# Fewer, larger DMAs for the rows of z1, and the third piece of the triples on both halves of TensorE's columns

## The chip, the core and the metric

The kernel runs on one core of one Trainium2 chip. The metric is the device time of one execution in microseconds (us), less being better. TensorE (PE) does matrix products into PSUM, ScalarE (ACT) and VectorE (DVE) compute and copy, GpSimd (POOL) issues the gathers from the embedding tables, and SyncE (SP) issues most of the other DMAs. Each engine works through its own list of instructions in order and meets the others at semaphores.

## The reference, cut to what matters

The batch has 2048 samples and 26 fields. Each field looks up a row of 32 numbers in its table; two layers of a compressed interaction network follow, summed over the 32 numbers, and then a tower of three dense layers.

```python
e = jnp.stack([tbl_0[ids[:, 0]], ..., tbl_25[ids[:, 25]]], axis=1)      # 2048 x 26 x 32
def _cin_layer(x_prev, x0, W, b):
    return jnp.einsum('bik,bjk,hij->bhk', x_prev, x0, W) + b[None, :, None]
x1 = _cin_layer(e, e, W1, b1)                                           # 128 maps
x2 = _cin_layer(x1, e, W2, b2)                                          # 128 maps
z = jnp.sum(jnp.concatenate([x1, x2], axis=1), axis=-1)                 # 2048 x 256
h = jnp.concatenate([z, dense_ctx], axis=1)
h = jnp.maximum(h @ W_top1 + b_top1, 0.0)                               # 272 -> 512
h = jnp.maximum(h @ W_top2 + b_top2, 0.0)                               # 512 -> 256
y = h @ W_top3
```

Because of the sum over the 32 numbers, the half of z from x1 (z1) needs only sums of products of two fields, and the half from x2 (z2) only sums of products of three (triples), each times a weight that is folded together once.

## The kernel before, in words

The samples go in 16 tiles of 128. Per tile `t`:

- **Gather.** POOL issues 18 indirect DMAs (L416) for the 18 larger tables, up to five tiles ahead of their use (`gathered` has five buffers). The 8 small tables are looked up by PE with one-hot matrices that DVE builds (`one_hots`, L430; `pick_rows`, L917, 40 and 36 matmuls; `place_rows`, L567).
- **Transpose and products.** DVE turns the rows round (`transposed`, L579): a partition is then one of the 32 numbers of one of four blocks of 32 samples, and index r (0 to 31) is the sample within its block. `products` (L606 to L625) fills `prod[h]` with the products of two fields, for 16 values of r (a half h = 0, 1): 192 columns, which are three pieces of 64. ACT builds `bd` (`diagonal`, L769), the fields of the tile as a block diagonal.
- **Triples** (L904, `triples(t, g)`). A group g is 8 values of r; there are four a tile, two in each half h. For each r and each piece there are two matmuls, one on either half `u` of PE's rows (64 partitions), each 64 columns of products against 64 columns of `bd`. A piece's results stand in 64 partitions of PSUM, which are the half of PE's columns that it uses: piece 0 in partitions 0 to 63 of `ps_t[0]`, piece 1 in 64 to 127 of it, piece 2 (the third) in 0 to 63 of `ps_t[1]`. A group is 48 matmuls, and the profile shows two records of each (x96). Of the 48, each of the two quarters of PE in the first column half gets 16, each of the two in the second gets 8.
- **Copies** (L730, `triples_out(t, g)`). After each group ACT copies it out of PSUM into `tt` with nine instructions: five for the first two pieces, four for the third. A next group waits in PE until they are done (`t_copied`), since there is one buffer.
- **Moves** (L377, `move_gx(t)`). When all four groups of the tile are copied, SP issues 33 DMAs within SBUF that put single sums of pairs into rows: 13 of 9 rows each and 5 of one row into `gx` (part of the tile `late`), 13 of 4 rows each and two more (9 and 4 partitions of 5 rows) into `tt`. SP also issues, tile by tile, the spread of the one-hot indices (L339) and the store of the results (L381).
- **z2** (L933) is 29 matmuls of 128 by 128 with the folded weights; from the 17th (`MOVED_FROM`) on they need the moved rows, as does **z1** (L943, three matmuls). Then come the dense layers: `top1` (L955 to L958), `top2` (L967), `top3` (L974), with ACT's `z_out`, `h1_out`, `h2_out`, `y_out` between.

The order on PE is written out by hand, one stage for each s from 2 to 15: group 0 of tile s, a lookup, `top1(s-2)`, group 1, `top2(s-2)`, 8 pieces of z2(s-1), group 2, 8 pieces, a lookup, group 3, `top3(s-2)`, 13 pieces of z2(s-1), z1(s-1). ACT and DVE have written-out orders that match it. Before stage 2 lie tiles 0 and 1 and the folding of the weights; after stage 15 the rest of z2(15) and the last dense layers.

Of the kernel before, what the change touches and what calls it, by code (L numbers as in the profile page):

```python
# [32 lines left out]
HALF = FIELDS // 2  # L33
# [69 lines left out]


# [5 lines left out]
ARRAYS = [(0, 0), (0, 1), (1, 0), (2, 0), (2, 1), (1, 1)]  # L110
# [3 lines left out]
MOVES = 2 * HALF + NLONE + 2  # L114
# [42 lines left out]
def build(nc, ap, tables, out):  # L157
# [3 lines left out]
    with ctx:  # L161
# [147 lines left out]
        t_done, t_copied = sem("t_done"), sem("t_copied")  # L309
# [36 lines left out]
        def _(sp):  # L346
# [75 lines left out]
        def _(dve):  # L422
# [173 lines left out]
            def products(t, h, n):  # L596
# [127 lines left out]
        def _(act):  # L724
# [36 lines left out]
            def diagonal(t, i):  # L761
                p = t % 2
                if i == 0:

                    wait(act, t_done, GROUPS * (t - 1))
                    act.wait_ge(et_done, 3 * t + 3)
                    act.wait_ge(s_side, 1)
# [5 lines left out]
            def triples_out(t, g):  # L773
                p = t % 2
                if g == 0:

                    wait(act, z_done, t - 1)
                act.wait_ge(t_done, GROUPS * t + g + 1)
# [11 lines left out]
                for n, row, rows, at, s0, c0, count in parts:  # L790
                    last = copy(
                        tt[p][at:at + rows, s0:s0 + count, :].rearrange("p s (q r) -> p s q r", q=QUADS)[:, :, :, samples],
                        ps_t[n][row:row + rows, :, :].rearrange("p q (r s) -> p s q r", s=COLS)[
                            :, c0:c0 + count, :, :])
                last.then_inc(t_copied, 1)
# [35 lines left out]
            for g in range(GROUPS):  # L831
                triples_out(0, g)
            for i in range(SIDE):
                diagonal(1, i)
            for g in range(GPH):
                triples_out(1, g)
# [15 lines left out]
            for g in range(GPH, GROUPS):  # L852
                triples_out(1, g)
# [3 lines left out]
            for s in range(2, TILES):  # L857
                z_out(s - 2)
                triples_out(s, 0)
                h1_out(s - 2)  # L860
                triples_out(s, 1)
                h2_out(s - 2)
                triples_out(s, 2)
# [3 lines left out]
                triples_out(s, 3)  # L867
# [17 lines left out]
        def _(pe):  # L885
# [7 lines left out]
            def triples(t, g):  # L893
# [313 lines left out]
```

## Time and profile before

| what | value |
|---|---|
| time, median of 3 runs | 567.65 us (561.66, 567.65, 576.43) |
| the profiled execution | 565.78 us, its span 563.8 us |
| PE matmul busy | 459.0 us (81%) |
| DVE busy | 340.6 us (60%) |
| ACT busy | 324.4 us (58%) |
| POOL busy | 297.6 us (53%), over after 389 us |
| mean granted TensorE clock | 0.915 |

"Busy" counts instructions that run on an engine; the issuing of DMAs is not in it, so SP, which only issues, has no row. An engine's list runs in order, so its share of busy time says nothing about where a stretch of the span is lost: that is read from the stretch itself, by the wait that ends last in it. The rows further down give, for timelines, the start in us, how long the group of instructions took, engine, line, operation, tiles and count, and in brackets the idle time ahead of it with what ended that.

### The profile page before, as it was taken

The page shows a single profiled execution, that of the slowest core. Times are in us where ns is not written, and L with a number is a line of the kernel's source. Part 1 is how long each engine was busy: PE and PEld are TensorE (multiplying, and loading weights), DVE is VectorE, ACT ScalarE, POOL GpSimd, SP SyncE. Part 2 cuts the span into 40 slices and gives each one's busy share as a digit, 9 for nine tenths or more (in the row PEclk, how much of TensorE's full clock was granted, in tenths as well). Part 3 has the DMA queues.
Part 4 walks back from the last instruction along what each step waited for, and adds up shares of the span by engine and source line. Part 5 has one row for each costly group of instructions (what it writes and reads, how often), then busy time and mean ns, then how long its engine had stood idle before and what let it go on. Part 6 is the DMA issues. An engine that isn't in the chain of part 4 may idle for free.

```text
span 563.8 us, 21872 instructions
## 1 busy us (share of the span) xinstructions
PE 459.0 (81%) x9121; PEld 419.0 (74%) x9121; DVE 340.6 (60%) x1514; ACT 324.4 (58%) x868; POOL 297.6 (53%) x295
## 2 busy tenths in 40 slices
PE   3946526928998989989989999998979997987647
PEld 2636525827987888978888888888969996987646
DVE  7868698550786666666664747684865676640000
ACT  2844536342465667756767575766666774687312
POOL 6877877777777777777777777774000000000000
PEclk9995766957899999989998999999999997999788
DMA  8500000311110211011101111111010000000000
GB/s 332 170 15 15 10 14 13 116 34 20 36 20 18 40 19 39 21 39 20 38 19 38 19 38 21 40 19 34 9 26 7 26 8 9 7 6 8 7 5 1
DMA packets 23875, 19.42 MB, mean 34 GB/s; under 512 B 10721, under 2 KB 22401, under 8 KB 23649
## 3 DMA queue, kind: packets, MB, share of 16 engines
q1 hardware_dynamic: 13824, 11.82, 6.8%
q0 software_dynamic: 9216, 4.74, 4.9%
q8 instruction: 71, 1.16, 0.9%
q10 hardware_dynamic: 736, 1.47, 0.8%
q14 instruction: 28, 0.22, 0.1%
HBM read 16.00 MB, written 0.04 MB: 28 GB/s over the span
## 4 chain that ended last, share of the span: by engine, by line
PE 47%; SPq 19%; ACT 18%; issue 6%; POOL 3%; DMA 3%; DVE 3%; DVEq 0%; ACTq 0%
PE ps_t L904 24%; SPq L377 19%; ACT tt L730 16%; PE ps_z L933 11%; PE ps_s L917 4%; POOL gathered L416 3%; DMA tt<-tt 2%; PE ps L967 2%; PE ps_z L943 1%; PE ps L957 1%; ACT w2t L769 1%; PE ps L958 1%; DVE prod L619 1%; DVE prod L625 1%; PE ps L974 1%
## 5 line engine op out<-in xcount | busy, mean ns | idle before, releaser
L416 POOL DMA_INDIRECT gathered<-in_tbl,idx_all x288 | 296.8, 1031 | 90.3 <-issue 87.5
L730 ACT ACTIVATE tt<-ps_t 32x96 f32<-32x96 f32 (+6 forms) x592 | 228.4, 386 | 145.0 <-PE ps_t L904 125.3
L933 PE MATMUL ps_z<-tt,cw 128*128 128x128 f32 x928 | 128.9, 300 | 33.4 <-DMA tt<-tt 32.6
L933 PEld LDWEIGHTS ps_z<-tt,cw 128*128 128x128 f32 x928 | 121.1, 212 | 39.5 <-DMA tt<-tt 35.2
L567 DVE TENSOR_REDUCE gathered<-ps_s 128x128 f32<-128x384 f32 x32 | 17.8, 557 | 146.1 <-PE ps_s L917 110.5
L904 PE MATMUL ps_t<-w2t,prod 64*64 64x64 f32 x3072 | 80.2, 234 | 25.9 <-ACT tt L730 11.5
L904 PE MATMUL ps_t<-bd,prod 64*64 64x64 f32 x3072 | 81.4, 237 | 24.1 <-ACT tt L730 14.7
L904 PEld LDWEIGHTS ps_t<-bd,prod 64*64 64x64 f32 x3072 | 73.0, 141 | 33.0 <-issue 16.8
L904 PEld LDWEIGHTS ps_t<-w2t,prod 64*64 64x64 f32 x3072 | 71.6, 139 | 34.2 <-ACT tt L730 11.5
L619 DVE TENSOR_TENSOR prod<-et,ps_e 128x16 f32<-128x16 f32 (+3 forms) x832 | 94.4, 190 | 0.0
L625 DVE TENSOR_TENSOR prod<-et,ps_e 128x256 f32<-128x256 f32 (+4 forms) x224 | 80.7, 418 | 1.1
L917 PE MATMUL ps_s<-hot_table,one_hot 125*128 125x96 bf16 x1216 | 60.9, 209 | 4.9 <-DVE gathered L567 2.8
L430 DVE TENSOR_SCALAR one_hot<-ids_b,row_no 125x1024 bf16<-125x1024 f16 x160 | 64.0, 473 | 0.1
L917 PEld LDWEIGHTS ps_s<-hot_table,one_hot 125*128 125x128 bf16 x1216 | 56.0, 100 | 9.0 <-issue 6.9
L579 DVE STREAM_TRANSPOSE et<-gathered 128x416 f32<-128x416 f32 x32 | 28.7, 900 | 4.5 <-DMA gathered<-in_tbl,idx_all 4.2
L730 ACT ACTIVATE late<-ps_z 128x128 f32<-128x128 f32 (+2 forms) x24 | 6.1, 267 | 42.9 <-PE ps_z L943 40.2
L967 PE MATMUL ps<-late 128*128 128x128 f32 x240 | 30.6, 281 | 0.0
L967 PEld LDWEIGHTS ps<-late 128*128 128x128 f32 x240 | 27.9, 192 | 0.9
L957 PE MATMUL ps<-late 128*128 128x128 f32 x120 | 27.7, 313 | 0.1
L958 PE MATMUL ps<-late 128*128 128x128 f32 x120 | 24.2, 285 | 0.0
L606 DVE COPY ps_e<-et 128x208 f32<-128x208 f32 x64 | 23.6, 368 | 0.2
L811 ACT ACTIVATE late<-ps,small 128x128 f32<-128x128 f32 x60 | 17.2, 369 | 7.4 <-PE ps L958 7.2
(114 smaller groups left out, 301.6 us busy)
## 6 DMA issues: line engine op xcount, KB each, us to landing
gathered<-in_tbl,idx_all POOLq DMA_INDIRECT x288
ids_b<-hot_ids SPq DMA_DIRECT2D x14, 256.0 KB
late<-tt SPq DMA_DIRECT2D x208, 4.5 KB
tt<-tt SPq DMA_DIRECT2D x208, 2.0 KB
w2t<-in_w2t SPq DMA_DIRECT2D x2, 832.0 KB, 12.9
tt<-in_hot SPq DMA_DIRECT2D x1, 1280.0 KB, 13.1
late<-tt SPq DMA_DIRECT2D x80, 0.5 KB
late<-in_wt ACTq DMA_DIRECT2D x2, 512.0 KB
```

The lines of the kernel that those rows point to most:

```text
L377: sp.dma_start(to, of).then_inc(gx_ready[p], 16)
L416: pool.indirect_dma_start(out=gathered[:, b, f * DIM:(f + 1) * DIM], out_offset=None, in_=tables[f], in_offset=bass.IndirectOffsetOnAxis(a ...
L430: last = nc.vector.tensor_scalar(one_hot[0:HOT_P, c, :, :].rearrange("p j s -> p (j s)").rearrange("p (i s) -> p i s", i=2), ids_b[t % 2][ ...
L619: return nc.vector.tensor_tensor(prod[h][:, :, at:at + count], e[:, :, f0 + p0:f0 + q + 1], e_ps[:, :, f0 + q:f0 + q + 1].broadcast_to([P, ...
L625: nc.vector.tensor_tensor(prod[h][:, :, at:at + ny * nx].rearrange("p r (y x) -> p r y x", x=nx), e[:, :, f0 + p0:f0 + p1].unsqueeze(2).br ...
L730: return nc.scalar.activation(dst, src, ACT.Copy)
L904: last = nc.tensor.matmul(ps_t[piece // 2][first:first + PIECE, u * SIDE:(u + 1) * SIDE, j * COLS:(j + 1) * COLS], prod[h][rows, r - h * H ...
L917: last = nc.tensor.matmul(ps_s[:, jj * PARTS * DIM:(jj + 1) * PARTS * DIM], one_hot[0:HOT_P, c, j, :], hot_table[:, j, c, :, :].rearrange( ...
L933: nc.tensor.matmul(z2_ps, cw[:, c, :], tt[p][:, pieces[c][1], :], start=(i == 0), stop=(i == N_PIECES - 1))
L957: nc.tensor.matmul(ps_1[:, cols], wt1[:, 0, cols], z[:, 0, :], start=False, stop=False)
L958: last = nc.tensor.matmul(ps_1[:, cols], wt1[:, 1, cols], z[:, 1, :], start=False, stop=True)
L967: last = nc.tensor.matmul(ps_2[:, m * P:(m + 1) * P], wt2[:, c, m * P:(m + 1) * P], h1[:, c, :], start=(c == 0), stop=(c == M1 - 1))
```

## The change

Three things change together.

1. `move_gx` issues 5 DMAs in place of 33: the 13 of nine rows become one of 117 rows, the 13 of four rows become one of 52, the 5 of one row become one of 5; the other two stay. The rows come in another order, for which the weights of z1 are laid out (on the host). The semaphore count `MOVES` follows.
2. In the triples, two values of r are taken together, and the third piece of the odd one goes to the second half of PE's columns, that is to partitions 64 to 127 of `ps_t[1]`. `ps_t[1]` now holds a whole half h (two groups). Each of the four quarters of PE gets 12 of a group's 48 matmuls.
3. ACT copies the first two pieces after each group as before (five instructions), and the third piece once in each half, for 16 values of r: four instructions for the even and four for the odd ones, each of the size of before, writing every second sample (`slice(h * HR + odd, (h + 1) * HR, 2)`). `t_done` and `t_copied` become pairs of semaphores, one for the first two pieces and one for the third; the first is given two matmuls before a group's end. The order on PE in a stage becomes group 0, lookup, group 1, `top1`, 13 pieces of z2, group 2, `top2`, lookup, group 3, `top3`, 16 pieces of z2, z1; on ACT `h1_out`, `diagonal` and `h2_out` shift with it.

```diff
-ARRAYS = [(0, 0), (0, 1), (1, 0), (2, 0), (2, 1), (1, 1)]
+TURN = [(0, 0), (1, 0), (2, 0), (1, 1), (0, 1), (2, 1)]
-MOVES = 2 * HALF + NLONE + 2
+MOVES = 5
...
             def move_gx(t):
                 p, k = t % 2, t // 2
-                sp.wait_ge(t_copied, GROUPS * (t + 1))
+                for n in range(2):
+                    sp.wait_ge(t_copied[n], PARTS_OF[n] * (t + 1))
                 wait(sp, z_done, t - 1)
-                moved = [(gx[p][b * E_LOW:(b + 1) * E_LOW, :], tt[p][0:E_LOW, S_E + b, :]) for b in range(HALF)]
-                moved += [(tt[p][PIECE + b * E_HIGH:PIECE + (b + 1) * E_HIGH, SLOT_ONE[1], :],
-                           tt[p][E_AT:PIECE, S_0 + 1 + b, :]) for b in range(HALF)]
-                moved += [(gx[p][HALF * E_LOW + j:HALF * E_LOW + j + 1, :],
-                           tt[p][ONE_X:ONE_X + 1, S_E + HALF + j, :]) for j in range(NLONE)]
+                moved = [(gx[p][0:E_LOW * HALF, :], tt[p][0:E_LOW, S_E:S_E + HALF, :]),
+                         (tt[p][PIECE:ONE_B_ROWS, SLOT_ONE[1], :], tt[p][E_AT:PIECE, S_0 + 1:S_0 + 1 + HALF, :]),
+                         (gx[p][E_LOW * HALF:GX_ROWS, :], tt[p][ONE_X:ONE_X + 1, S_E + HALF:S_E + HALF + NLONE, :])]
...
+            def first_two_out(t, g):
+                if g == 0:
+                    wait(act, z_done, t - 1)
+                act.wait_ge(t_done[0], PARTS_OF[0] * t + g + 1)
...
+            def third_out(t, h):
+                act.wait_ge(t_done[1], PARTS_OF[1] * t + h + 1)
+                own = C_B + U0 - OWN_FIRST
                 kept = KEPT_AT[1] // BLOCK * BLOCK
+                for odd in range(2):
+                    samples, first = slice(h * HR + odd, (h + 1) * HR, 2), odd * PIECE
+                    for row, rows, at, s0, c0, count in [
+                            (0, PIECE, 0, S_1, 0, HALF + 1),
+                            (kept, BLOCK, 0, S_OWN, own, OWN_SLOTS),
+                            (kept, BLOCK, BLOCK, S_OWN, own + OWN_SLOTS, OWN_SLOTS),
+                            (0, BLOCK, 0, S_E, C_B, HALF + NLONE)]:
+                        last = copy_triples(t, 1, first + row, rows, at, s0, c0, count, samples)
+                last.then_inc(t_copied[1], 1)
...
             for s in range(2, TILES):
                 z_out(s - 2)
-                triples_out(s, 0)
+                first_two_out(s, 0)
+                first_two_out(s, 1)
+                third_out(s, 0)
                 h1_out(s - 2)
-                triples_out(s, 1)
-                h2_out(s - 2)
-                triples_out(s, 2)
+                first_two_out(s, 2)
                 if s < LAST:
                     for i in range(SIDE):
                         diagonal(s + 1, i)
-                triples_out(s, 3)
+                h2_out(s - 2)
+                first_two_out(s, 3)
+                third_out(s, 1)
                 y_out(s - 2)
...
-                wait(pe, t_copied, GROUPS * t + g)
-                for j in range(GR):
-                    r = g * GR + j
-                    for piece, u in ARRAYS:
-                        rows, first = slice(u * ARRAY, (u + 1) * ARRAY), piece % 2 * PIECE
-                        last = nc.tensor.matmul(
-                            ps_t[piece // 2][first:first + PIECE, u * SIDE:(u + 1) * SIDE, j * COLS:(j + 1) * COLS],
-                            prod[h][rows, r - h * HR, PIECE_AT[piece]:PIECE_AT[piece] + PIECE],
-                            bd[p][rows, r, :, :], start=True, stop=True)
-                last.then_inc(t_done, 1)
+                wait(pe, t_copied[0], PARTS_OF[0] * t + g)
+                if g % GPH == 0:
+                    wait(pe, t_copied[1], PARTS_OF[1] * t + h)
+                for j in range(0, GR, 2):
+                    for piece, odd in TURN:
+                        r = g * GR + j + odd
+                        n = piece // 2
+                        first = (odd if n == 1 else piece) * PIECE
+                        c0 = ((r - h * HR) // 2 if n == 1 else j + odd) * COLS
+                        for u in range(QUADS // SIDE):
+                            rows = slice(u * ARRAY, (u + 1) * ARRAY)
+                            last = nc.tensor.matmul(
+                                ps_t[n][first:first + PIECE, u * SIDE:(u + 1) * SIDE, c0:c0 + COLS],
+                                prod[h][rows, r - h * HR, PIECE_AT[piece]:PIECE_AT[piece] + PIECE],
+                                bd[p][rows, r, :, :], start=True, stop=True)
+                        if j == GR - 2 and (piece, odd) == (0, 1):
+                            last.then_inc(t_done[0], 1)
+                if g % GPH == GPH - 1:
+                    last.then_inc(t_done[1], 1)
```

On SP, the part of its list between two spreads of indices, for one tile of the loop, was this (`late` holds `gx`; shapes are partitions by elements):

```order
L339 DMA ids_b<-hot_ids 128x2x512
L377 DMA late<-tt 9x128 x13
L377 DMA tt<-tt 4x128 x13
L377 DMA late<-tt 1x16x8 x5
L377 DMA tt<-tt 9x640
L377 DMA tt<-tt 4x640
L381 DMA out<-y 1x128
```

and is now this:

```order
L344 DMA ids_b<-hot_ids 128x2x512
L381 DMA late<-tt 117x1x128
L381 DMA tt<-tt 52x1x128
L381 DMA late<-tt 5x1x128
L381 DMA tt<-tt 9x640
L381 DMA tt<-tt 4x640
L385 DMA out<-y 1x128
```

The store and the next spread now follow five moves in place of 33.

On ACT, the copies of group 0 and group 1 of a tile, up to those of group 2, with `h1_out` and `h2_out` (L811 and L819 before, L833 and L841 now), were this:

```order
L730 ACTIVATE tt<-ps_t 128x56x8
L730 ACTIVATE tt<-ps_t 64x52x8
L730 ACTIVATE tt<-ps_t 64x56x8
L730 ACTIVATE tt<-ps_t 32x12x8 x4
L730 ACTIVATE tt<-ps_t 32x72x8
L730 ACTIVATE tt<-ps_t 32x20x8
L811 ACTIVATE late<-ps,small 128x128 x4
```

with the same six rows of copies behind it for group 1, and are now this, from group 1 on (group 0 has only the first four rows):

```order
L734 ACTIVATE tt<-ps_t 128x56x8
L734 ACTIVATE tt<-ps_t 64x52x8
L734 ACTIVATE tt<-ps_t 32x12x8 x2
L734 ACTIVATE tt<-ps_t 32x20x8
L734 ACTIVATE tt<-ps_t 64x56x8
L734 ACTIVATE tt<-ps_t 32x12x8 x2
L734 ACTIVATE tt<-ps_t 32x72x8
L734 ACTIVATE tt<-ps_t 64x56x8
L734 ACTIVATE tt<-ps_t 32x12x8 x2
L734 ACTIVATE tt<-ps_t 32x72x8
L833 ACTIVATE late<-ps,small 128x128 x4
```

Nine instructions behind each group have become five behind a half's first group and thirteen behind its second.

On PE, the end of group 1's surroundings in a stage was this (L967 is `top2`, L933 z2, L917 the lookup, L974 `top3`, L904 the triples):

```order
L904 MATMUL ps_t<-bd,prod 64x2x32 x48
L967 MATMUL ps<-late 128x128 x8
L933 MATMUL ps_z<-tt,cw 128x128 x8
L904 MATMUL ps_t<-bd,prod 64x2x32 x48
L933 MATMUL ps_z<-tt,cw 128x128 x8
L917 MATMUL ps_s<-hot_table,one_hot 128x96 x40
L904 MATMUL ps_t<-bd,prod 64x2x32 x48
L974 MATMUL ps<-late,small 1x128 x2
L933 MATMUL ps_z<-tt,cw 128x128 x13
```

and is now this, from the last product of `top1` (L992), which stood ahead of group 1, to z2 (now L967; `top2` is L1001, the lookup L950, `top3` L1008, the triples L933):

```order
L992 MATMUL ps<-late 128x128
L967 MATMUL ps_z<-tt,cw 128x128 x13
L933 MATMUL ps_t<-bd,prod 64x2x32 x48
L1001 MATMUL ps<-late 128x128 x8
L950 MATMUL ps_s<-hot_table,one_hot 128x96 x40
L933 MATMUL ps_t<-bd,prod 64x2x32 x48
L1008 MATMUL ps<-late,small 1x128 x2
L967 MATMUL ps_z<-tt,cw 128x128 x16
```

The work between groups 1 and 2 is now `top1` and 13 pieces of z2, between groups 2 and 3 `top2` and a lookup.

## Rows read from the trace of the kernel before

**Rows 1.** The page's chain that ended last, by line.

```profile
PE ps_t L904 24%; SPq L377 19%; ACT tt L730 16%; PE ps_z L933 11%; PE ps_s L917 4%; POOL gathered L416 3%; DMA tt<-tt 2%; PE ps L967 2%; PE ps_z L943 1%; PE ps L957 1%; ACT w2t L769 1%; PE ps L958 1%; DVE prod L619 1%; DVE prod L625 1%; PE ps L974 1%
```

**Rows 2.** Table by stretch: length, busy PE, PEld, DVE, ACT, POOL, clock, DMA share, GB/s.

```profile
130.83:163.80 32.97, 31.11 (x605) 27.84 (x604) 19.05 (x87) 18.73 (x47) 25.05 (x27) 0.90 0.12 26
...
366.84:395.29 28.45, 25.91 (x566) 23.81 (x565) 19.41 (x90) 18.73 (x47) 16.87 (x17) 1.00 0.13 27
...
424.72:448.63 23.91, 23.88 (x566) 22.66 (x565) 15.70 (x68) 18.73 (x47) 0.00 (x0) 1.00 0.07 18
...
503.04:563.80 60.76, 42.27 (x633) 39.18 (x632) 1.66 (x15) 22.11 (x63) 0.00 (x0) 0.89 0.03 6
```

**Rows 3.** Waits of PE: who waited for whom, us in total, times, longest.

```profile
PE ps_z L933 <- DMA tt<-tt: 32.6, 7, 10.1
PE ps_t L904 <- ACT tt L730: 26.2, 23, 3.7
```

**Rows 4.** Timeline of SP: the last tile's moves, the first 13 and the last two.

```profile
526.27 9.65 SPq L377 DMA_DIRECT2D late<-tt  x13
...
547.29 1.49 SPq L377 DMA_DIRECT2D tt<-tt  x2
```

**Rows 5.** Timelines of PE and SP around two groups of triples.

```profile
108.25 2.13 PE L904 MATMUL ps_t<-w2t,prod 64*64 64x64 f32 x77
...
157.49 2.08 PE L904 MATMUL ps_t<-bd,prod 64*64 64x64 f32 x96
...
110.02 8.18 SPq L377 DMA_DIRECT2D tt<-tt  x13
...
146.38 0.44 SPq L339 DMA_DIRECT2D ids_b<-hot_ids  x1
163.29 3.01 SPq L377 DMA_DIRECT2D late<-tt  x4
```

**Rows 6.** The page's costliest groups: POOL's gathers (busy, mean ns, idle before).

```profile
L416 POOL DMA_INDIRECT gathered<-in_tbl,idx_all x288 | 296.8, 1031 | 90.3 <-issue 87.5
```

**Rows 7.** Timeline of PE in the tile of 424.72 to 448.63.

```profile
424.72 2.08 PE L904 MATMUL ps_t<-bd,prod 64*64 64x64 f32 x96
426.74 1.70 PE L917 MATMUL ps_s<-hot_table,one_hot 125*128 125x96 bf16 x36
...
430.60 2.08 PE L904 MATMUL ps_t<-bd,prod 64*64 64x64 f32 x96
...
434.50 1.95 PE L933 MATMUL ps_z<-tt,cw 128*128 128x128 f32 x16
...
440.38 1.86 PE L917 MATMUL ps_s<-hot_table,one_hot 125*128 125x96 bf16 x40
442.25 2.08 PE L904 MATMUL ps_t<-bd,prod 64*64 64x64 f32 x96
...
444.86 3.17 PE L933 MATMUL ps_z<-tt,cw 128*128 128x128 f32 x26
```

**Rows 8.** Timeline of ACT in the same tile: the nine copies of group 0.

```profile
426.93 3.59 ACT L730 ACTIVATE tt<-ps_t 128x448 f32<-128x448 f32 x9 [1.56 <-PE ps_t L904]
```

**Rows 9.** ACT's groups by shape: count, busy us, mean ns, idle before.

```profile
L730 ACT ACTIVATE tt<-ps_t 32x96 f32<-32x96 f32 x256 | 61.5, 240 | 3.0
L730 ACT ACTIVATE tt<-ps_t 32x576 f32<-32x576 f32 x64 | 41.0, 640 | 0.7
...
L730 ACT ACTIVATE tt<-ps_t 64x448 f32<-64x448 f32 x64 | 34.4, 538 | 0.8
...
L769 ACT ACTIVATE bd<-et,side 128x1024 f32<-128x1024 f32 x16 | 17.5, 1142 | 5.9 <-DVE et L592 5.7
```

**Rows 10.** Timelines of PE and DVE in tiles 0 and 1, ahead of the loop.

```profile
50.07 3.68 PE L904 MATMUL ps_t<-bd,prod 64*64 64x64 f32 x96 [3.69 <-ACT tt L730]
...
69.48 0.56 DVE L567 TENSOR_REDUCE gathered<-ps_s 128x128 f32<-128x384 f32 x1 [4.65 <-PE ps_s L917]
...
124.29 5.92 PE L933 MATMUL ps_z<-tt,cw 128*128 128x128 f32 x26 [10.15 <-DMA tt<-tt]
```

More of the change, by code:

```diff
@@ L308, in build @@
         prod_ready = [sem(f"prod_ready{h}") for h in range(2)]
-        t_done, t_copied = sem("t_done"), sem("t_copied")
+        t_done = [sem(f"t_done{n}") for n in range(2)]
+        t_copied = [sem(f"t_copied{n}") for n in range(2)]
         gx_ready = [sem(f"gx_ready{p}") for p in range(2)]
@@ L771, in diagonal, with copy_triples @@
                     last.then_inc(bd_ready, 1)
-            def triples_out(t, g):
-                p = t % 2
+            def copy_triples(t, n, row, rows, at, s0, c0, count, samples):
+                return copy(
+                    tt[t % 2][at:at + rows, s0:s0 + count, :].rearrange("p s (q r) -> p s q r", q=QUADS)[:, :, :, samples],
+                    ps_t[n][row:row + rows, :, :].rearrange("p q (r s) -> p s q r", s=COLS)[:, c0:c0 + count, :, :])
+            def first_two_out(t, g):
                 if g == 0:
@@ L790, in triples_out @@
[L790 to L795, printed above, removed]
+                for row, rows, at, s0, c0, count in [
+                        (0, P, 0, S_0, C_ONE, HALF + 1), (PIECE, PIECE, PIECE, S_1, 0, HALF),
+                        (0, BLOCK, 2 * BLOCK, S_OWN, own, OWN_SLOTS),
+                        (0, BLOCK, 3 * BLOCK, S_OWN, own + OWN_SLOTS, OWN_SLOTS),
+                        (BLOCK, BLOCK, BLOCK, S_E, C_LONE, NLONE)]:
+                    last = copy_triples(t, 0, row, rows, at, s0, c0, count, samples)
@@ new lines, in first_two_out @@
+                last.then_inc(t_copied[0], 1)
+            def third_out(t, h):
+                act.wait_ge(t_done[1], PARTS_OF[1] * t + h + 1)
+                own = C_B + U0 - OWN_FIRST
+                kept = KEPT_AT[1] // BLOCK * BLOCK
+                for odd in range(2):
+                    samples, first = slice(h * HR + odd, (h + 1) * HR, 2), odd * PIECE
+                    for row, rows, at, s0, c0, count in [
+                            (0, PIECE, 0, S_1, 0, HALF + 1),
[4 more added lines that the diff above has]
+                last.then_inc(t_copied[1], 1)
@@ L797, in z_out, with half_out @@
+            def half_out(t, h):
+                for g in range(h * GPH, (h + 1) * GPH):
+                    first_two_out(t, g)
+                third_out(t, h)
             def z_out(t):
@@ L829, in _ @@
                 diagonal(0, i)
-            for g in range(GROUPS):
-                triples_out(0, g)
+            for h in range(2):
+                half_out(0, h)
             for i in range(SIDE):
                 diagonal(1, i)
-            for g in range(GPH):
-                triples_out(1, g)
+            half_out(1, 0)
             act.wait_ge(s_fold, 4)
@@ L851, in _ @@
             act.dma_start(wt2[:, :, :], ap["wt2"]).then_inc(s_top, 16)
-            for g in range(GPH, GROUPS):
-                triples_out(1, g)
+            half_out(1, 1)
             for i in range(SIDE):
@@ L925, in z2_part @@
                 if lo == 0:
-                    pe.wait_ge(t_copied, GROUPS * (t + 1))
+                    for n in range(2):
+                        pe.wait_ge(t_copied[n], PARTS_OF[n] * (t + 1))
                     wait(pe, z_ready, t)
@@ L1032, in _ @@
                     pick_rows(3, 1)
+                top1(s - 2)
+                z2_part(s - 1, 0, 13)
+                triples(s, 2)
                 top2(s - 2)
-                z2_part(s - 1, 0, MOVED_FROM // 2)
-                triples(s, 2)
-                z2_part(s - 1, MOVED_FROM // 2, MOVED_FROM)
                 if s + 2 < TILES:
```

20 lines of the change are left out of this document (6 added, 14 removed).

## The prediction, made before the changed kernel was run

> **What bounds the kernel now.** I read the chain of waits first [rows 1]. Three things share it: the triples on PE (24%), SP's moves (19%) and ACT's copies out of PSUM (16%). The change touches all three, so the shares do not tell which ends last where. The table by stretch does [rows 2]. Its rows run from the first triples of one tile to those of the next. In the tile from 424.72 PE works 23.88 of 23.91 us: there PE alone is the bound. The 13 tiles from 130.83 to 503.04 take 372.2 us, 28.6 each, and the stretch behind them 60.76. So the loop loses about 4.7 us a tile against a tile that only computes, and the reader should ask where. There are three answers.
>
> - PE waits for moved rows: 32.6 us in 7 waits [rows 3]. SP needs 9.65 us for 13 moves, 0.74 each, and the whole row of 33 runs from 526.27 to 548.78, 22.5 us [rows 4]. In a tile of 24 to 29 us that is sometimes too late.
> - Groups of triples are stretched while no semaphore holds them. The one from 108.25 has 77 of its 96 records out after 2.13 us and ends at 114.14, where the 10.15 us of idle time before 124.29 begin [rows 5, 10]: 5.9 us, with SP issuing moves beside it. The one at 157.49 takes 2.08 while SP is silent from 146.82 to 163.29 [rows 5]. POOL gathers in both, and stretched groups end when POOL does. I read it as PE being fed late while both SP and POOL issue. The tile from 366.84 shows the size: 28.45 us, 4.5 over the clean one, without a wait for moves to speak of [rows 2]. ACT explains some 1.2 of it, about one of its waits a tile: 26.2 us in 23 [rows 3]. That leaves 3.3.
> - PE waits for ACT's copies, those 26.2 us.
>
> POOL needs (296.8 + 90.3)/16 = 24.2 us of gathers a tile [rows 6]. That is a floor which the new loop comes near; it also says that POOL is done at about 390 us, 387.1 after its start.
>
> **The triples.** A group costs 2.02 us (424.72 to 426.74) [rows 7]. A 128-column matmul of z2 costs 3.17/13 = 0.24 [rows 7], so a 64-column one should cost 0.12 in its quarter of PE. The 16 matmuls that the two busy quarters get make 1.95, nearly the whole 2.02. So columns in the busiest quarter are the limit, and with 12 of them a group costs 1.52. The bounds are 1.52 and 2.02 (nothing gained). I take 1.55, nearest to the column price, with a little start that does not shrink. PE's own work a tile falls by 4 x 0.47 = 1.9, to 22.0.
>
> **The copies.** Nine copies take 3.59 [rows 8]. One group's share of the third piece is 0.538 + 2 x 0.240 + 0.640 = 1.66 [rows 9], 1.70 with its gaps. So the first two pieces take 1.89 and a half's third piece 3.40. In all ACT does what it did. Writing every second sample is not in the trace; the shapes' sizes are the same, and I take their price. Bounds: no change, or more (priced among the rivals).
>
> A tile, step by step. ACT starts 0.19 after a group (426.93 against 424.72 + 2.02) and PE goes on 0.06 after ACT. The 36-matmul lookup is 36/40 of 1.87, 1.68; top1 is 430.60 - 426.74 - 1.68 = 2.18; top2 is 434.50 - 430.60 - 2.02 = 1.88; the other lookup 1.87; top3 444.86 - 442.25 - 2.02 = 0.59; 13 pieces with z1 448.63 - 444.86 = 3.77 [rows 2, 7].
>
> - Group 0 to 1: PE 1.55 + 1.68 = 3.2; ACT 1.55 + 0.19 + 1.89 + 0.06 = 3.7. ACT ends it.
> - Group 1 to 2: PE 1.55 + 2.18 + 13 x 0.24 = 6.8; ACT 1.74 + 1.89 + 3.40 + 0.06 = 7.1. ACT.
> - Group 2 to 3: PE 1.55 + 1.88 + 1.87 = 5.3; ACT 3.7. PE.
> - Group 3 to the next tile: PE 1.55 + 0.59 + 3.77 + 3 x 0.24 = 6.6; ACT 7.1. ACT.
>
> That is 23.2 us where the clean tile had 23.9: of 1.9 us saved 1.2 go to waits for ACT, which are late next. DVE's busy time in a clean tile is 15.70 [rows 2], so it keeps up.
>
> **The moves.** Five DMAs. The last two, of 45 and 20 rows, take 1.49 together [rows 4], as much each as those of 9 rows, so I price a DMA and not its rows: 5 x 0.75 = 3.7 us. The other bound prices rows: 0.74/9 x 239 rows = 19.7. At 3.7 they have landed some 10 us before z2 asks, and the 32.6 us of waits go. The feeding of PE improves with it: of 3.3 us a tile 3.3 x 3.7/22.5 = 0.5 stay. While POOL runs a tile is then 23.7. The store and the spread of indices, queued behind the moves, only come earlier.
>
> **Ahead of the loop** (now until 130.83). In tile 0 groups run at the lower of the clock's two levels (1.2 GHz), 3.68, with 3.69 of waiting for copies between two [rows 10]. Shorter groups and the third piece taken out of two of the waits (1.7 each), put back once, take some 5 us out of the chain to the lookup for which DVE idles 4.65 [rows 10]; I count 4.65. Tile 1's first half saves two groups, 1.9; its second 0.5, and 4.3 from the stretched group (5.9 to 1.55). The wait of 10.15 goes, and 2.7 of the 5.92 that 13 pieces cost after it, against 3.17 warm [rows 7, 10]. New: group 0 of tile 2 needs, behind ACT's 7.1, two block diagonals of 1.14 [rows 9], 9.4 - 1.55 = 7.9, where PE has 3.8 of work: 4.1. Sum 4.65 + 1.9 + 0.5 + 4.3 + 10.15 + 2.7 - 4.1 = 20. Loop from 111.
>
> **Sum.** Tile 2 has a lookup more and starts cold: 23.7 + 1.9 + 1.5 = 27.1 (32.97 before). Ten tiles at 23.7, until POOL ends, are 237; two at 23.2 are 46.4. The last stretch starts at 421.5. Of its 60.76 us PE works 42.27 at a mean clock of 0.89 [rows 2]; less 1.9 for groups, less some 3 for the clock that the two long waits cost, and some 5 of waits for ACT that stay: 42.4. Span 463.9. The profiled execution was 565.78 against a span of 563.8, so **466 us**. That execution is 0.3% under the median of the three runs (567.65; 561.66 to 576.43), which is less than they differ. About 2% is what can be told from no change.
>
> **Rivals.**
>
> - *PE stays fed late* (13%): the gathers alone do it. For: no stretched group after POOL ends. Against: the group at 157.49. Then 2.8 more in 11 tiles and 4.3 ahead: 501.
> - *A group's time is a matter of issue* (9%): 96 records in 2.02 us are 21 ns each, and their number is unchanged. Groups stay at 2.02, each ACT-bound step grows by 0.47, the tile to 25.1: 13 x 1.9 + 3 + 2 = 30 more, 496. Against: 0.24 halves to 0.12. The Trainium skill speaks for this one ("TensorE: Matmul & The Clock Gate", "Wait — 56ns, not 53.3ns?"): starts never come closer than about 25 ns, however few the columns. By that a group would take 96 x 25 ns = 2.4 us before and after; the trace, with 21 ns, is already under it.
> - *Rows are priced* (4%): SP needs 19.7 us, PE waits some 3 us a tile again and stays fed late: about 525.
> - *The stepped copies run at half the rate per element* (5%): between 96 and 576 elements a copy grows by 0.83 ns each [rows 9]. The third piece has 1216 elements a part, 1.0 us; twice that is 2.0 more a half, 4.0 a tile: 56 over all, 522. The Trainium skill has a rule for it ("Advanced Engine Details and Errata", "SBUF Cachelines"): lines of 16 bytes, and a penalty where every access meets another line. With steps of 8 bytes two samples share one; no row here shows such a copy.
> - *Slower* (2%): the same copies, but dearer. The place is the wait of group 2 and of the next tile's group 0. Each us on a half costs 28 us (13 tiles, twice, and both ends). 100 us are gained, so it turns at 3.6 us a half, 2.8 times the present price per element: at four times 6.1 x 28 = 170, 636.
>
> That the change does not do what it says is out: the order shows five moves, and 48 matmuls a group.
>
> **Numbers.** My case has 64%, 450 to 482 by its bounds (0.6 us on a tile is 8; 5 at either end). With late feeding and the issue floor the range is 449 to 503 and leaves out 14%; 3% is below it. Every case but the last and its neighbourhood is faster by over 2%: 0.96, within 0.02, slower 0.02.
>
> **What would show it.** Right: no wait of z2 for DMA; groups of 1.6 us, also beside SP; ACT as releaser of groups 1, 2 and 0 with waits under 1 us; POOL's end at the same 390 us, with tiles 13 to 15 still to do. Wrong: groups still at 2.0; copies of 64x448 over 0.6; a move over 1 us; DVE's transposes waiting for gathers, which would make POOL the bound.

## The result, and the profile after

The changed kernel takes **481.57 us** (median; 478.72 to 485.03 in 4 runs). The kernel before took 566.95 beside it (561.66 to 576.43 in 4). The ratio is 0.8523, with a 95% interval from 0.8432 to 0.8614. The forecast was 466, with a range of 449 to 503: the time lies inside it, 15.6 us above the number.

The page of the changed kernel, the chain that ended last, by engine and by line:

```profile
PE 44%; ACT 34%; issue 10%; DVE 6%; POOL 4%; DMA 1%; another core or an unknown queue 1%; ACTq 0%; DVEq 0%
ACT tt L734 32%; PE ps_t L933 23%; PE ps_s L950 9%; PE ps L1001 6%; POOL gathered L420 4%; PE ps_z L967 3%; DVE prod L623 2%; DVE prod L629 2%; DVE one_hot L434 1%; DVE et L583 1%; DMA idx_all<-in_idx 1%; DMA gathered<-in_tbl,idx_all 1%; PE ps L991 0%; ACT w2t L773 0%
```

SP, with 19% of the chain in [rows 1], is gone from it. ACT's copies now have twice the share that they had. The waits of PE answer to [rows 3]:

```profile
PE ps_t L933 <- ACT tt L734: 29.8, 37, 2.0
...
PE ps_t L933 <- issue: 5.2, 7, 1.0
PE ps_t L933 <- ACT bd L773: 4.1, 1, 4.1
```

No wait of z2 for a DMA is left (32.6 us before). The line "issue" is time in which PE waited for nothing that the profile shows. It stood in the kernel before too, and was longer there:

```profile
PE ps_t L904 <- issue: 8.4, 28, 1.0
```

The table by stretch (columns as in [rows 2]) shows tile 2, the ten tiles behind it, the first tile without gathers, and the last stretch:

```profile
111.56:138.50 26.94, 26.20 (x604) 25.06 (x605) 22.93 (x108) 19.12 (x47) 20.54 (x22) 0.91 0.16 29
...
138.50:390.81 252.31, 228.46 (x5640) 214.60 (x5641) 189.50 (x871) 191.50 (x471) 192.78 (x196) 1.00 0.17 31
390.81:414.68 23.87, 22.18 (x565) 21.03 (x565) 18.90 (x89) 19.13 (x48) 0.95 (x1) 1.00 0.05 10
437.90:479.90 42.00, 35.59 (x632) 33.12 (x632) 0.00 (x0) 22.47 (x64) 0.00 (x0) 1.00 0.04 8
```

The span is 16.0 us over the forecast's 463.9, and this table says where. The loop starts at 111.56 (forecast 111), tile 2 takes 26.94 (27.1), the last stretch 42.0 (42.4). The ten tiles take 252.3 where 237 stood: 25.2 each, not 23.7. That is 15.3 of the 16.0, and these ten are tiles in which POOL gathers (its last gather ends at 392).

A tile among them, and one at their end, in the timelines of PE, ACT and SP (a row: start, length, engine, line, count, idle time before it):

```profile
263.62 1.83 PE L933 MATMUL ps_t<-bd,prod 64*64 64x64 f32 x86 [0.98 <-ACT tt L734]
265.73 0.74 PE L933 MATMUL ps_t<-bd,prod 64*64 64x64 f32 x10 [0.28 <-issue]
...
266.89 1.87 ACT L734 ACTIVATE tt<-ps_t 128x448 f32<-128x448 f32 x5 [2.73 <-PE ps_t L933]
...
263.54 0.84 SPq L381 DMA_DIRECT2D late<-tt  x1
264.42 0.69 SPq L381 DMA_DIRECT2D tt<-tt  x1
265.17 0.73 SPq L381 DMA_DIRECT2D late<-tt  x1
265.94 1.42 SPq L381 DMA_DIRECT2D tt<-tt  x2
...
390.81 1.84 PE L933 MATMUL ps_t<-w2t,prod 64*64 64x64 f32 x96 [0.76 <-ACT tt L734]
...
394.67 1.63 PE L933 MATMUL ps_t<-w2t,prod 64*64 64x64 f32 x96 [0.38 <-ACT tt L734]
...
392.75 1.87 ACT L734 ACTIVATE tt<-ps_t 128x448 f32<-128x448 f32 x5 [1.38 <-PE ps_t L933]
```

SP's five moves begin 0.08 us before group 0 and last until 267.36. Group 0 breaks up, ends at 266.47, and ACT's first copy starts 3.27 us after the group's start. At 390.81, beside POOL's last gather, the same five moves stand beside group 0, which takes 1.84, and ACT starts after 1.94. Below, "the delay" of a group is this time, from its first matmul to ACT's first copy. In the tile from 414.68, without a gather, it is 1.71, and the group's row takes 1.63. In the ten tiles the mean delays of groups 0 to 3 are 2.84, 1.92, 1.83 and 1.77 (2.41 to 3.86 for group 0). Of group 0's 2.84 only 2.15 are its own row, as a mean. The other 0.69 lie between its last record and ACT's start, where the clean group has 0.08: what ACT waits for comes late too, and not only the matmuls.

### The profile page after: what moved, and what is told of

Read it like the earlier page. It is cut to its first block, busy times and chain, and to the rows that moved or that the text cites. A ratio compares the mean times of both kernels' runs of the same rounds, so it can differ in the third digit from the quotient of the medians.

```text
span 479.9 us, 21441 instructions
## 1 busy us (share of the span) xinstructions
PE 400.4 (83%) x9121; PEld 369.8 (77%) x9121; DVE 341.4 (71%) x1514; ACT 330.8 (69%) x868; POOL 300.8 (63%) x295
## 4 chain that ended last, share of the span: by engine, by line
PE 44%; ACT 34%; issue 10%; DVE 6%; POOL 4%; DMA 1%; another core or an unknown queue 1%; ACTq 0%; DVEq 0%
ACT tt L734 32%; PE ps_t L933 23%; PE ps_s L950 9%; PE ps L1001 6%; POOL gathered L420 4%; PE ps_z L967 3%; DVE prod L623 2%; DVE prod L629 2%; DVE one_hot L434 1%; DVE et L583 1%; DMA idx_all<-in_idx 1%; DMA gathered<-in_tbl,idx_all 1%; PE ps L991 0%; ACT w2t L773 0%
## 5 line engine op out<-in xcount | busy, mean ns | idle before, releaser
L420 POOL DMA_INDIRECT gathered<-in_tbl,idx_all x288 | 300.0, 1042 | 90.4 <-issue 87.5
L734 ACT ACTIVATE tt<-ps_t 32x96 f32<-32x96 f32 (+5 forms) x592 | 237.2, 401 | 108.2 <-PE ps_t L933 96.7
L967 PE MATMUL ps_z<-tt,cw 128*128 128x128 f32 x928 | 111.0, 277 | 1.5 <-ACT late L825 1.5
L967 PEld LDWEIGHTS ps_z<-tt,cw 128*128 128x128 f32 x928 | 106.3, 192 | 5.1 <-issue 5.0
L933 PE MATMUL ps_t<-bd,prod 64*64 64x64 f32 x3072 | 61.7, 233 | 26.8 <-ACT tt L734 14.5
L933 PE MATMUL ps_t<-w2t,prod 64*64 64x64 f32 x3072 | 59.4, 227 | 26.5 <-ACT tt L734 15.3
L933 PEld LDWEIGHTS ps_t<-bd,prod 64*64 64x64 f32 x3072 | 56.5, 146 | 32.2 <-issue 19.1
L933 PEld LDWEIGHTS ps_t<-w2t,prod 64*64 64x64 f32 x3072 | 54.2, 140 | 31.8 <-issue 14.6
L950 PE MATMUL ps_s<-hot_table,one_hot 125*128 125x96 bf16 x1216 | 61.2, 212 | 6.3 <-DVE gathered L571 3.3
L950 PEld LDWEIGHTS ps_s<-hot_table,one_hot 125*128 125x128 bf16 x1216 | 57.4, 101 | 9.4 <-issue 5.2
L1001 PE MATMUL ps<-late 128*128 128x128 f32 x240 | 30.7, 281 | 0.0
L1001 PEld LDWEIGHTS ps<-late 128*128 128x128 f32 x240 | 27.9, 192 | 0.9
L991 PE MATMUL ps<-late 128*128 128x128 f32 x120 | 26.3, 301 | 0.0
L992 PE MATMUL ps<-late 128*128 128x128 f32 x120 | 23.2, 276 | 0.0
L773 ACT ACTIVATE bd<-et,side 128x1024 f32<-128x1024 f32 x16 | 17.5, 1141 | 6.4 <-DVE et L596 6.3
L833 ACT ACTIVATE late<-ps,small 128x128 f32<-128x128 f32 x60 | 17.1, 368 | 3.9 <-PE ps L992 3.5
```

Source lines behind the costliest of these rows:

```text
L420: pool.indirect_dma_start(out=gathered[:, b, f * DIM:(f + 1) * DIM], out_offset=None, in_=tables[f], in_offset=bass.IndirectOffsetOnAxis(a ...
L734: return nc.scalar.activation(dst, src, ACT.Copy)
L933: last = nc.tensor.matmul(ps_t[n][first:first + PIECE, u * SIDE:(u + 1) * SIDE, c0:c0 + COLS], prod[h][rows, r - h * HR, PIECE_AT[piece]:P ...
L950: last = nc.tensor.matmul(ps_s[:, jj * PARTS * DIM:(jj + 1) * PARTS * DIM], one_hot[0:HOT_P, c, j, :], hot_table[:, j, c, :, :].rearrange( ...
L967: nc.tensor.matmul(z2_ps, cw[:, c, :], tt[p][:, pieces[c][1], :], start=(i == 0), stop=(i == N_PIECES - 1))
L991: nc.tensor.matmul(ps_1[:, cols], wt1[:, 0, cols], z[:, 0, :], start=False, stop=False)
```

## The experiments

**1. Each part alone.** First the five moves without the new triples: the kernel before with the change's `move_gx` and `z_rows`.

```
- MOVES = 2 * HALF + NLONE + 2
+ MOVES = 5
...
```

> Only the five moves; the triples, their order and their copies stay as before. Theory (the two parts add up, and the moves carry most of it): no wait of z2 for a DMA is left, the loop starts near 121 (130.8 less the 10.2 us wait), tiles take 25.2 while POOL gathers (23.9 of the clean tile plus about 1.3 of late feeding) and 23.9 after it, the last stretch about 45 (60.8 less 16 us of moves): 495 us, 485 to 505. Rival 1 (the triples carry the gain, the moves give back only the waits of 32.6 and 10 us): about 523. Rival 2 (the moves are the whole gain): 482.

Measured: 494.34 us (488.83 to 497.02), ratio 0.8641 (0.8483 to 0.8798). Its table by stretch:

```profile
144.13:403.25 259.12, 247.48 (x5641) 230.79 (x5640) 189.47 (x873) 186.95 (x470) 186.82 (x190) 1.00 0.17 30
403.25:427.07 23.82, 23.80 (x565) 22.66 (x564) 18.86 (x89) 18.70 (x47) 0.00 (x0) 1.00 0.04 9
```

The sum came out, and partly by luck, as two parts missed in opposite directions: the loop started at 117.2 (121 expected), and the ten tiles took 25.9 each (25.2). Without gathers the tile is 23.82 with PE busy for 23.80, as in [rows 2]. Both alternatives are out.

Then the triples with the old 33 moves: the changed kernel with the old `move_gx` and `z_rows`.

```
- MOVES = 5
+ MOVES = 2 * HALF + NLONE + 2
...
```

> The triples' new placing, turn and copies, with the 33 moves as before. Theory (SP's 19.7 us of moves and their landing still end the tile): z2 waits for DMAs in every tile, groups of triples are still stretched beside the moves, tiles of about 27 while POOL gathers and 25 after, last stretch about 56: 528 us, 512 to 545. Rival 1 (the shorter groups alone give what the change gives): about 500. Rival 2 (the parts only work together, this one alone gives nothing): 560 to 570.

Measured: 573.0 us (571.2 to 584.14), ratio 1.010 (0.998 to 1.022): nothing gained, and my theory missed by 45 us. The second rival came closest (the parts only work together), 3 us beyond its 570. The rows are of its profiled execution, at 584.14 the longest of its five. A wait of PE:

```profile
PE ps_z L969 <- DMA tt<-tt: 49.7, 7, 15.3
```

Its table by stretch:

```profile
288.66:322.74 34.08, 28.93 (x565) 25.80 (x565) 18.89 (x87) 19.13 (x48) 25.85 (x28) 0.90 0.17 27
413.31:436.96 23.65, 21.97 (x565) 20.82 (x565) 16.57 (x72) 19.10 (x47) 0.00 (x0) 1.00 0.07 19
436.96:468.11 31.15, 24.60 (x565) 23.31 (x565) 21.13 (x104) 19.24 (x48) 0.00 (x0) 0.89 0.07 16
```

A tile that meets neither wait nor gathers is as short as could be wished, 23.65. The next takes 31.15, because the moves need their 22 us and z2 waits: 49.7 us in 7 waits, more than the 32.6 of before, though this execution is itself 11 us over the median. In the loop, beside the gathers, groups that SP's moves accompany last up to 9.4 us, where the kernel before has at most 4.8. I had counted the old stretch; the faster groups were stretched further. The clock takes part in it: in the four longest (9.4, 7.2, 7.2 and 7.0 us) 0.71, 0.66, 0.77 and 0.54 were granted, and 0.92 as a mean of the tiles from 158.14 to 382.13, where the kernel before had 0.99 (163.80 to 395.29). So the triples are worth some 9 to 13 us where the moves are few (494.3 - 481.6 = 12.8 by the medians; experiment 1's four runs alone are 8 us apart, and experiment 6 gives 8.5) and nothing that can be told where they are many.

**2. The price of the stepped copies.** The third piece's two halves of PE's columns take samples r and r + 8 of a half, and not r and r + 1, so that a copy writes its samples side by side:

```
-                        r = g * GR + j + odd
...
+                        r = h * HR + odd * (HR // 2) + g % GPH * (GR // 2) + j // 2 if n == 1 else g * GR + j + odd
...
-                    samples, first = slice(h * HR + odd, (h + 1) * HR, 2), odd * PIECE
+                    samples, first = slice(h * HR + odd * (HR // 2), h * HR + (odd + 1) * (HR // 2)), odd * PIECE
```

> The third piece's turn goes over samples r and r+8 of a half in place of r and r+1, so that its copies write rows side by side and not every second element; the same matmuls, the same result. Theory (the stepped writes cost 0.06 us in each 32x576 copy, 0.05 in each 64x448 and 0.01 in each stepped 32x96, 0.56 us a tile, all of it on the path): 32x576 back to 640 ns, 64x448 to 538, the copies behind groups 1 and 3 0.28 us shorter, 482 less 8 = 474 us. Rival (ACT's copies are hidden behind PE or POOL): 480 to 483.

Measured: 480.89 us (477.75 to 481.78), ratio 0.8463 (0.8349 to 0.8577), no different from 481.57. Two of ACT's groups by shape (count, busy us, mean ns) in the changed kernel:

```profile
L734 ACT ACTIVATE tt<-ps_t 32x576 f32<-32x576 f32 x64 | 45.0, 703 | 0.7
...
L734 ACT ACTIVATE tt<-ps_t 64x448 f32<-64x448 f32 x64 | 37.8, 591 | 1.2
```

The same two in this one:

```profile
L734 ACT ACTIVATE tt<-ps_t 32x576 f32<-32x576 f32 x64 | 41.1, 642 | 0.7
...
L734 ACT ACTIVATE tt<-ps_t 64x448 f32<-64x448 f32 x64 | 34.5, 540 | 1.2
```

The price was read rightly: stepped, 61 and 51 ns more, and [rows 9] come back with the samples side by side. Yet the time stayed. Its table by stretch:

```profile
136.20:391.23 255.03, 231.31 (x5641) 215.62 (x5641) 189.68 (x871) 186.24 (x471) 193.01 (x197) 1.00 0.18 31
391.23:414.36 23.13, 21.99 (x564) 20.85 (x565) 18.75 (x88) 18.62 (x48) 0.00 (x0) 1.00 0.05 9
```

Timelines of PE and ACT around one group 0 of it:

```profile
161.25 1.30 PE L932 MATMUL ps_t<-bd,prod 64*64 64x64 f32 x73 [0.56 <-ACT tt L734]
...
164.18 0.71 PE L932 MATMUL ps_t<-bd,prod 64*64 64x64 f32 x8 [0.35 <-issue]
...
165.89 1.88 ACT L734 ACTIVATE tt<-ps_t 128x448 f32<-128x448 f32 x5 [4.08 <-PE ps_t L932]
```

Without gathers the tile is 23.13, the saving whole (23.67 with the stepped copies, experiment 4). Beside them the ten tiles take 25.5 each, since group 0's mean delay went from 2.84 to 3.68 (4.64 in the rows shown): 0.84 more against the 0.54 saved. Neither theory had that: the saving is real, and was given back in the place where PE is fed late. Why the delay grew stays open.

**3. The moves at another time.** Each tile's five moves wait until group 1 of the next tile is done; they then stand beside top1 and z2:

```
+                if 1 <= t < LAST:
+                    sp.wait_ge(t_done[1], PARTS_OF[1] * (t + 1) + 1)
```

> After's kernel with the five moves of a tile held until group 1 of the next tile is done, so that SP issues nothing beside group 0. Theory (group 0 is fed late because SP issues beside it while POOL gathers; about 1 us a tile in ten tiles): from group 0's start to ACT's first copy 1.8 us instead of 2.4 to 3.9, tiles of 24.2 while POOL gathers, 482 less 10 = 472 us. Rival 1 (POOL's gathers alone, or something else at the start of a tile): group 0 stays at 2.4 to 3.9, 481. Rival 2 (the moves land too late for z2's second part): waits of z2 for a DMA, 485 or more.

Measured: 469.71 us (468.62 to 470.91), ratio 0.8273 (0.8173 to 0.8372). Its table by stretch:

```profile
138.31:378.45 240.14, 222.01 (x5641) 210.32 (x5641) 190.21 (x872) 191.64 (x471) 183.52 (x186) 1.00 0.17 32
```

Timelines of PE, ACT and SP around one group 0 and the first move behind group 1:

```profile
258.49 1.78 PE L935 MATMUL ps_t<-bd,prod 64*64 64x64 f32 x96 [0.76 <-ACT tt L736]
...
260.33 1.88 ACT L736 ACTIVATE tt<-ps_t 128x448 f32<-128x448 f32 x5 [1.29 <-PE ps_t L935]
...
264.23 0.84 SPq L383 DMA_DIRECT2D late<-tt  x1
```

Group 0's delay is 1.84 here and 1.83 as a mean; the ten tiles take 24.0 each, 1.2 less. z2 and top1, now beside the moves, cost what they did (6.9 and 4.2 us a tile, as in the clean tile of the changed kernel), and z2 waits for no DMA. The theory holds. (The store and the spread of indices, behind the moves in SP's list, went with them; experiment 5 puts five other DMAs in their place.)

The same wait one step later, on `t_copied[1]` in place of `t_done[1]`, puts the moves beside group 2:

> After's kernel with the moves held until the first half's third piece is copied, which is when group 2 starts. Theory (late feeding belongs to whatever group runs while SP issues and POOL gathers): group 0 takes 1.8 us to ACT's first copy as in the kernel with the moves after group 1, group 2 takes 2.4 to 3.9 in place of 1.8; tiles of about 25 while POOL gathers, 480 us. Rival (it belongs to the start of a tile, or the length of the row of copies): group 2 stays at 1.8 and the time at 470.

Measured in one run: 472.51 us. Timelines of PE and ACT around one group 2:

```profile
318.25 2.00 PE L935 MATMUL ps_t<-bd,prod 64*64 64x64 f32 x91 [0.47 <-ACT tt L736]
320.56 0.36 PE L935 MATMUL ps_t<-bd,prod 64*64 64x64 f32 x5 [0.31 <-issue]
...
321.80 1.87 ACT L736 ACTIVATE tt<-ps_t 128x448 f32<-128x448 f32 x5 [2.53 <-PE ps_t L935]
```

The stretch moved along: group 2's mean delay is 2.5 (1.98 to 3.55; 3.55 in the rows), group 0's 1.9. It was smaller there than beside group 0: the ten tiles take 24.6 each (245.60 from 135.68 to 381.28), 0.55 more than with the moves behind group 1, where beside group 0 it was 1.22. The whole time is only 2.8 us longer, not the 10 that I expected, since the loop also began 2.6 us earlier in this run.

**4. POOL silent.** The loop of the gathers ends after six tiles, and the counts that DVE waits for are cut to match. The kernel so leaves out the gathers of tiles 6 to 15 and computes these tiles from old rows; the gathers' issuing and their traffic are both gone from there on.

```
-            for t in range(TILES):
+            for t in range(6):
...
```

> After's kernel without the gathers of tiles 6 to 15 (those tiles are computed from old rows), so that POOL is silent from about 150 us on while SP still issues beside group 0. Theory (it takes both): from then on groups 0 of 1.7 to 1.9 to ACT's first copy and tiles of 23.9, as after POOL's end in the full kernel: 482 less 9 or 10 tiles of 1.3 = 469. Rival (SP's moves alone): groups 0 stay at 2.4 to 3.9, 481.

Measured in one run: 472.83 us. Its table by stretch:

```profile
333.35:357.02 23.67, 21.97 (x565) 20.83 (x565) 18.86 (x89) 19.16 (x48) 0.00 (x0) 1.00 0.08 20
```

Timelines of PE, ACT and SP around a group 0 with SP's moves beside it:

```profile
333.35 1.63 PE L933 MATMUL ps_t<-w2t,prod 64*64 64x64 f32 x96 [0.80 <-ACT tt L734]
334.91 1.70 PE L950 MATMUL ps_s<-hot_table,one_hot 125*128 125x96 bf16 x36
...
335.06 1.88 ACT L734 ACTIVATE tt<-ps_t 128x448 f32<-128x448 f32 x5 [1.16 <-PE ps_t L933]
...
333.26 0.85 SPq L381 DMA_DIRECT2D late<-tt  x1
```

With POOL silent SP's moves disturb nothing: group 0 takes 1.63 and its delay is 1.71 in every tile from 167.08 on, and tiles take 23.65 to 23.95. (Five other groups are longer, one at 2.84 with a granted clock of 0.51, none of them a group 0.) It takes both, SP's issues and POOL's gathers. 23.67 is the clean tile of the changed kernel; its own one, from 390.81, has 23.87 with the last gather beside group 0. With the gathers running and SP held from group 0 the tile was 24.0, so the gathers alone cost about 0.3 a tile.

**5. What of a move disturbs.** The real moves wait as in 3; beside group 0 stand five DMAs of one element:

```
+                for n in range(MOVES if 1 <= t < LAST else 0):
+                    sp.dma_start(scrap[0:1, n, :], ident[0:1, 0:1]).then_inc(s_scrap, 16)
...
```

> The real moves held until group 1 is done, and beside group 0 in their place five DMAs of one element each, to a scrap buffer that nobody reads. Theory A (SP's issuing itself is what disturbs): group 0 at 2.4 or more to ACT's first copy, tiles of about 25, 480 us. Theory B (the amount that a move writes or carries, rows and descriptors): group 0 stays at 1.8, tiles of 24.0, 470 us.

Measured in one run: 490.27 us. The timelines of SP, PE and ACT around one group 0:

```profile
193.28 3.01 SPq L374 DMA_DIRECT2D scrap<-ident  x5
...
193.35 1.58 PE L940 MATMUL ps_t<-w2t,prod 64*64 64x64 f32 x73 [0.90 <-ACT tt L741]
...
197.60 1.88 ACT L741 ACTIVATE tt<-ps_t 128x448 f32<-128x448 f32 x5 [3.70 <-PE ps_t L940]
```

Five DMAs that carry 20 bytes together delay group 0 by more than the real ones: 4.25 here, 3.5 as a mean, tiles of 26.0, and the time is 10 us over theory A. So it is the DMA as such that disturbs, its issue or its completion, and not the rows or bytes; the two were not taken apart. They take SP 0.60 us each, with next to nothing to move, against 0.74 for a real one.

Another group 0 of this run shows that the group's own matmuls need not be late:

```profile
165.95 3.00 SPq L374 DMA_DIRECT2D scrap<-ident  x5
...
166.02 1.63 PE L940 MATMUL ps_t<-bd,prod 64*64 64x64 f32 x96 [0.79 <-ACT tt L741]
167.58 0.62 PE L957 MATMUL ps_s<-hot_table,one_hot 125*128 125x96 bf16 x5
...
169.66 1.18 PE L957 MATMUL ps_s<-hot_table,one_hot 125*128 125x96 bf16 x24 [0.19 <-issue]
...
170.19 1.88 ACT L741 ACTIVATE tt<-ps_t 128x448 f32<-128x448 f32 x5 [3.61 <-remote]
```

All 96 records stand within 1.63 us, as if nothing were there. The lookup behind them, from 167.58 to 170.84, takes 3.26 in place of 1.70, and ACT, which waits for the group's semaphore, starts 2.54 us after its last record ("remote": the profile names no instruction that released it). Of the mean delay of 3.51 here, 2.36 are the group's row and 1.15 come behind it. So "PE fed late" names what all these rows have in common, late work of PE and a late signal from it; a cause below that is not shown.

**6. What the triples are worth undisturbed.** The old triples, with the moves held likewise:

> The triples, order and copies of before, with the five moves held until group 1 of the next tile is done: what the new triples are worth where SP disturbs neither. Theory (late feeding is most of what set the two kinds of triples apart in the loop; in a clean tile they are 0.1 to 0.2 us apart, since ACT's copies become the wait): ten tiles of 24.2 in place of 26.1, 494 less 18 = 476 us, some 6 us above the new triples with the moves after group 1 (469.7), and that mostly from the stretch before the loop and the last stretch. Rival 1 (old groups of 2.0 us cost 1.6 us a tile wherever they stand): 488. Rival 2 (the hold does nothing for the old triples): 494.

Measured: 478.24 us (477.17 to 479.11), ratio 0.8469 (0.8349 to 0.8588). The ten tiles take 24.4 each (244.04 from 141.15 to 385.19), with PE busy for 242.66 of them; the new triples take 24.0, with PE busy for 222.01. The edit is worth 8.5 us in this place, 3.9 of them in these ten tiles. PE's work fell by 20.7 there, and 16.7 turned into waits for ACT (18.8 in these tiles, none with the old triples). (In the old order the moves reach into group 2, which they still stretched to 2.4 to 3.0.)

**7. Both edits, and the order.** The held moves of 3 and the side-by-side samples of 2 together:

> The moves held until group 1 of the next tile is done and the thirds' samples side by side, both at once; nothing left out. Theory (the gain of the cheaper copies was given back in a group 0 that was fed still later; without SP beside group 0 it stays): tiles of 24.0 less 0.6 = 23.4 in the loop, 470 less 8 = 462 us. Rival (something else, POOL's gathers or DVE, holds the tile at 24.0): 470.

Measured: 464.77 us (460.06 to 465.55 in 6 runs), ratio 0.8273 (0.8183 to 0.8363). That is faster than both kernels: 3.5% below the changed one. Its ratio is the same as experiment 3's, each being taken to the runs of the kernel before beside it, so the ratios do not tell the two apart. The times do, though not from runs side by side: its slowest is below that one's fastest. The ten tiles take 23.66 each, 0.35 under experiment 3 where I expected 0.6; what became of the rest stays open.

Last, the turn. In that kernel each pair of samples gives first the six matmuls of one half of PE's columns, then the six of the other:

```
-TURN = [(0, 0), (1, 0), (2, 0), (1, 1), (0, 1), (2, 1)]
+TURN = [(0, 0), (0, 1), (2, 0), (1, 0), (1, 1), (2, 1)]
...
```

> The kernel with both edits (465 us), the same matmuls on the same parts of PE, but in another turn: of a pair of samples first the six of one half of PE's columns, then the six of the other. Theory (PE takes matmuls in their order, one at a time on each quarter, so that the turn between the halves is what makes them run side by side): only two quarters work at once, 2 x 24 rounds of 59 ns = 2.8 us a group in place of 1.6, tiles longer by about 4 x 1.2 us less ACT's waits of 1.3: some 27 us, 510 us. Rival (only the balance counts: a group is as long as its busiest quarter, whatever the order): 1.6 us a group, 465.

Measured in one run: 471.21 us. A row of PE's timeline, behind the gathers:

```profile
402.71 1.81 PE L934 MATMUL ps_t<-bd,prod 64*64 64x64 f32 x96 [0.43 <-ACT tt L736]
```

A group takes 1.81 against 1.63, far from my 2.8. The balance between the quarters does nearly all of it; the turn adds 0.18 a group, and the time of this one run is 6 us longer.

## Why the prediction was right, and where it missed

The forecast was 15.6 us low, and the time stands at the edge of the 450 to 482 that it gave its own case. One step failed, one term was mis-sized, and both in the same direction.

- **Moves: right.** 0.84, 0.69, 0.73 and 1.42 for two, 3.7 us as summed. Rows are not priced: even one element takes 0.60. z2's waits are gone.
- **Groups: right.** The 2.02 of the forecast ran from a group's start to PE's next work, where [rows 7] has a row of 2.08. By the same measure a group that nothing disturbs now takes 1.56 (334.91 - 333.35, a row of 1.63) against 1.55. The rival of an issue floor is out. Its 21 ns a record went to 15 (96 starts within 1.41 us: the group less its last record of 0.22). The Trainium skill has a floor of about 25 ns between two starts ("TensorE: Matmul & The Clock Gate", "Wait — 56ns, not 53.3ns?"); the trace does not agree for these matmuls, which go to different quarters of PE.
- **Copies: mis-sized.** I took the price without steps and left dearer ones to a rival. They cost 10% more, 61 and 51 ns each, which makes the clean tile 23.67 in place of 23.2; side by side it was 23.13, so the four steps of the tile were added up rightly but for the price of these copies. The rival of half the rate is out. The Trainium skill has SBUF in lines of 16 bytes, with a penalty where every access meets another line ("Advanced Engine Details and Errata", "SBUF Cachelines"). With steps of 8 bytes two samples still share one; the trace shows a price all the same, that tenth.
- **PE fed late: the step that failed.** It said that of 3.3 us a tile 3.3 x 3.7/22.5 = 0.5 stay. 25.23 less the clean 23.67 is 1.56: 0.34 from the gathers alone and 1.22 from SP's issues beside group 0. The pair of causes was the right one (experiments 3 and 4), with the reservation of experiment 5 on what "fed" means. The scaling was wrong: it spread the stretch evenly over SP's issuing time. But issues beside top1 and z2 cost nothing that the rows show (experiment 3), and those beside group 0 cost 0.24 us each if all five count, 0.4 if only the three that fall into it. The five moves start with group 0, and ACT and group 1 wait behind it. The forecast's own row for this stood in [rows 5], a stretched group with SP beside it.
- The two misses make 1.06 and 0.47 a tile, 1.53 together: the 15.3 us.
- **Rivals.** "The gathers alone feed PE late" came partly: 0.3 us a tile of the 3.3. No slower case showed. The sign of worry, copies over 0.6 for 64x448, stayed just away at 0.591; waits for ACT under 1 us did not hold, the longest is 2.0.
- **Ahead of the loop: right,** the new wait of 4.1 us for the block diagonal included. **Behind it: right in sum, by some luck.** Of the last stretch's 42.0 PE works 35.6 where 37.4 were counted, and waits 6.4 where 5 were. POOL was done at 392, against 390.
- What the forecast did not see at all: the two parts are no sum. The triples alone gave nothing.

## What to carry to other kernels

Ask of every DMA not only how long it takes and when it lands, but what the other engines do in the moment in which it is issued: the same five moves cost 12 us beside a group of short matmuls on the critical path, and nothing that the rows show when held until the next group was done. A stretch that goes with two causes is to be scaled by their overlap with the work that suffers, not by the total of one. And a copy's saved tenth, or a faster group, shows in the time only once the wait that takes its place is out of the way; try the two together.

## What the runs showed of the hardware

- While POOL issues gathers, a DMA issued by SP holds up PE where its matmuls are short, with no semaphore and no data between them. Five of one element stretched a group of 1.63 us to as much as 4.4, and in one case a lookup of 1.70 to 3.26 and the group's signal by 2.5 us. Neither SP alone (1.63, a delay of 1.71) nor much of it from POOL alone (1.63 to 1.84).
- z2's longer matmuls are not seen held up, and it is not their place alone that spares them: in the kernel before they stand beside SP's issues and the gathers at three places of a stage, and of 238 starts there none comes later than 214 ns after the one ahead (112 in the median), where a lookup's comes up to 493 and a triple's up to 573 ns after. Whether their length does was not tried. Nor is it settled what the three engines share, or why the size differs from tile to tile (delays of 1.9 to 4.6).
- PE seems to take matmuls past those that still wait for their quarter. With six in a row for one half, a group grew by 0.18 us, where one at a time in order would have made 1.2 (my estimate of 2.8 less 1.63). From about 0.3 us into the group at 402.71 its records start in fours, some 59 ns from one four to the next, as they do with the halves in turn.
- Writing every second 4-byte element from PSUM to SBUF cost ACT a tenth more for copies of 448 and 576 elements.
